# A decoder layer with top-2 experts: the table of expert slots built on chip instead of by indirect transfers

## The edit

The DRAM table, its scatters and the look-up of its cells are gone. Each token's slot is split into a lane (0 to 127) and a tile (one of 64: 8 experts of 8 tiles). VectorE builds one-hots of both for each choice, the tile's multiplied by the token number and by the gate; TensorE contracts them over the tokens, which gives for every lane and tile the token and the gate. VectorE adds these cells over the batches in SBUF. For batches 0 to 2 the one-hots are built in the next batch ahead of the state mask ("P"), and the product runs in its score loop, as a step of its own in the order of the units; for batch 3 both run at the end of the attention part. The expert part reads row numbers, destinations and gates of all experts from SBUF. `lane_hot` lies in `xn`, `tile_hot` in `xb`. A slot that overflows gets a tile number outside the range.

```diff
+def with_cells(b, steps):
+    steps = [(b, n) for n in steps]
+    at = steps.index((b, "Ab01")) + 1
+    return steps[:at] + [(b - 1, "cells")] + steps[at:] if b else steps
...
+            def expert_cells(b):
+                o = unit_is_free(pe, b, "cells")
+                for k in range(2):
+                    pe.wait_ge(lanes_hot, b * 2 + k + 1)
+                    pe.wait_ge(tiles_hot, b * 2 + k + 1)
+                    for t in range(NT):
+                        mm = pe.matmul(o[:, k * 2 * NS:(k + 1) * 2 * NS], lane_hot[:, t, k, :],
+                                       tile_hot[:, t, k].rearrange("p w s -> p (w s)"), start=t == 0, stop=t == NT - 1)
+                mm.then_inc(fills(b, "cells"), 1)
...
                     if n < NC * NT:
                         scores(n)
+                    if b and n == 1:
+                        expert_cells(b - 1)
                     if n >= 2:
                         values(n - 2)
...
                 mm.then_inc(fills(b, "pre"), 1)
+                if not more:
+                    expert_cells(b)
...
+            def lanes_one_hot(b, k):
+                dve.drain()
+                dve.wait_ge(rows_stored, b * 32 + 48)
+                shape = [P, NT, P]
+                dve.tensor_tensor(lane_hot[:, :, k], cv["lane"].unsqueeze(1).broadcast_to(shape),
+                                  lane[:, :, k:k + 1].broadcast_to(shape), ALU.is_equal).then_inc(lanes_hot, 1)
+
+            def tiles_one_hot(b, k):
+                shape = [P, NT, NS]
+                dve.drain()
+                dve.tensor_tensor(tile_hot[:, :, k, 1], cv["tile"].unsqueeze(1).broadcast_to(shape),
+                                  tile[:, :, k:k + 1].broadcast_to(shape), ALU.is_equal)
+                dve.drain()
+                dve.tensor_tensor(tile_hot[:, :, k, 0], tile_hot[:, :, k, 1], token[:].unsqueeze(2).broadcast_to(shape), ALU.mult)
+                dve.drain()
+                dve.tensor_tensor(tile_hot[:, :, k, 1], tile_hot[:, :, k, 1],
+                                  share[:, :, k:k + 1].broadcast_to(shape), ALU.mult).then_inc(tiles_hot, 1)
+
+            def one_hots(b):
+                for k in range(2):
+                    lanes_one_hot(b, k)
+                    tiles_one_hot(b, k)
+
+            def add_cells(b):
+                u = unit_is_full(dve, b, "cells")
+                dve.tensor_tensor(cells[:].rearrange("p k w s -> p (k w s)"), cells[:].rearrange("p k w s -> p (k w s)"),
+                                  u[:, 0:4 * NS], ALU.add).then_inc(drains(b, "cells"), 1)
...
+                if b:
+                    one_hots(b - 1)
                 u = unit_is_full(dve, b, "P")
...
+                    if b and n == 0:
+                        add_cells(b - 1)
...
-                gates(turn)
+                gates(b)
                 slots()
                 if not more:
+                    one_hots(b)
                     experts_slots()
...
                 mix(b, V)
-                if b:
-                    routed(b)
-                    for i in range(2 * NT):
-                        scatter(i)
                 mix(b, G)
...
-                if not more:
-                    routed(b + 1)
-                    for i in range(2 * NT):
-                        scatter(i)
-
-                    pool.wait_ge(scattered, B * 16 * 2 * NT)
-                    pool.sem_inc(route_free, 1)
...
             def fetch(e, k):
 
-                pool.wait_ge(at_ready, e + 1)
-                pool.sem_inc(pool_waited, 1)
-                for t in range(CT):
-                    pool.indirect_dma_start(cell[:, t, :], None, table,
-                                            bass.IndirectOffsetOnAxis(now_at[:, t:t + 1], 0)).then_inc(cell_loaded, 16)
-                pool.wait_ge(row_ready, e + 1)
-                pool.sem_inc(pool_waited, 1)
+                if e >= 2:
+                    for j in range(2):
+                        pool.wait_ge(rt_drained[j], e * 2 - 1)
                 for t in range(CT):
                     pool.indirect_dma_start(rows[k][:, t, :], None, tokens,
-                                            bass.IndirectOffsetOnAxis(row[k][:, t:t + 1], 0)).then_inc(rows_loaded[t // 2], 16)
+                                            bass.IndirectOffsetOnAxis(row[:, e, t:t + 1], 0)).then_inc(rows_loaded[k][t // 2], 16)
```

More of the change, by code:

```diff
@@ L32 @@
 CT = C // P
-REGION = 2 * C
-TABLE = NE * REGION + 2 * T
+NS = NE * CT
+AWAY = float(4 * NE * C)
 LN_EPS = 1e-5
@@ L85, in unit_order @@
         ahead = b + 1 < B
-        order += [(b, n) for n in HEAD_UNIT_STEPS + score_steps() + TAIL_UNIT_STEPS]
+        order += with_cells(b, HEAD_UNIT_STEPS + score_steps() + TAIL_UNIT_STEPS)
         order += [(b + 1, n) for n in FIRST_UNIT_STEPS if ahead] + [(b, "lg")]
         order += [(b + 1, n) for n in SECOND_UNIT_STEPS if ahead] + [(b, "pre")]
+    order += [(B - 1, "cells")]
     return order
@@ L110 @@
 for _n, _w in [("ident", P), ("pair", 32), ("slots", 2), ("before", P), *((f"spread{g}", P) for g in range(4)), ("heads", 32), ("iota", NE), ("token", NT), ("slot", CT),
-               ("region", NE), ("away", 2), ("second", 2), ("spare", CT), ("ones", P)]:
+               ("lane", P), ("tile", NS), ("spare", CT), ("ones", P)]:
     CONST[_n] = (_at, _at + _w)
@@ L135, in constants @@
     put("slot", np.arange(CT)[None] * P + p[:, None])
-    put("region", np.arange(NE)[None] * REGION)
-    put("away", NE * REGION + np.arange(2)[None] * T)
-    put("second", np.arange(2)[None] * C)
+    put("lane", np.arange(P)[None])
+    put("tile", np.arange(NS)[None] * P)
     put("spare", T + np.arange(CT)[None] * P + p[:, None])
@@ L147, in decoder_layer @@
     tokens = nc.dram_tensor("tokens", [T, D], F32).ap()
-    table = nc.dram_tensor("table", [TABLE, 2], F32).ap()
     with ExitStack() as stack:
@@ L155, in decoder_layer, with attention @@
         seen = stack.enter_context(nc.sbuf_tensor("seen", [P, NT + 1, 2 * NE], BF16))
-        e_at = stack.enter_context(nc.sbuf_tensor("e_at", [P, NE, CT], U32))
-        e_valid = stack.enter_context(nc.sbuf_tensor("e_valid", [P, NE, CT], F32))
-        attention(nc, unit, bank, cst, ones_bf, seen, e_at, e_valid, tokens, table, x, ctx, mask, const, vecs, mats,
+        row = stack.enter_context(nc.sbuf_tensor("row", [P, NE, CT], U32))
+        dest = stack.enter_context(nc.sbuf_tensor("dest", [P, NE, CT], U32))
+        gate = stack.enter_context(nc.sbuf_tensor("gate", [P, NE, CT], F32))
+        attention(nc, unit, bank, cst, ones_bf, seen, row, dest, gate, tokens, x, ctx, mask, const, vecs, mats,
                   maa_w1, maa_w2, dec_w1, dec_w2, Wq, bo, wg, out)
-        experts(nc, unit, bank, cst, e_at, e_valid, tokens, table, w_gate, w_down, out)
-def attention(nc, unit, bank, cst, ones_bf, seen, e_at, e_valid, tokens, table, x, ctx, mask, const, vecs, mats,
+        experts(nc, unit, bank, cst, row, dest, gate, tokens, w_gate, w_down, out)
+def attention(nc, unit, bank, cst, ones_bf, seen, row, dest, gate, tokens, x, ctx, mask, const, vecs, mats,
               maa_w1, maa_w2, dec_w1, dec_w2, Wq, bo, wg, out):
@@ L245, in attention @@
         rank8 = sb("rank8", [P, NT, 2, NE])
-        pick, rank, slot, away, over = (sb(n, [P, NT, 2]) for n in ("pick", "rank", "slot", "away", "over"))
-        slot_u = sb("slot_u", [P, NT, 2], U32)
+        pick, rank, over, steps, lane, tile, share = (
+            sb(n, [P, NT, 2]) for n in ("pick", "rank", "over", "steps", "lane", "tile", "share"))
         tot = sb("tot", [P, 2, NE])
         first_n, all_n = sb("first_n", [P, NE]), sb("all_n", [P, NE])
-        e_row, e_alt, e_first = (sb(n, [P, NE, CT]) for n in ("e_row", "e_alt", "e_first"))
+        not_first, nobody = (sb(n, [P, NE, CT]) for n in ("not_first", "nobody"))
+        cells = sb("cells", [P, 2, 2, NS])
+        lane_hot = xn[:].rearrange("p t (k l) -> p t k l", k=2)
+        tile_hot = xb[:].rearrange("p t (k w s) -> p t k w s", k=2, w=2)
         esum, gsum, token = (sb(n, [P, NT]) for n in ("esum", "gsum", "token"))
-        entry = sb("entry", [P, NT, 2, 2])
         loaded, mats_loaded = sem("weights_loaded"), sem("matrices_loaded")
@@ L274, in attention @@
         top_ready, et_ready, hot_ready = sem("top_ready"), sem("et_ready"), sem("hot_ready")
-        route_ready, route_free, scattered = sem("route_ready"), sem("route_free"), sem("scattered")
+        lanes_hot, tiles_hot = sem("lanes_one_hot"), sem("tiles_one_hot")
         waited = {e: sem(f"{e}_waited") for e in ("pe", "dve", "pool", "sp")}
@@ L396, in _ @@
             zeros = v_flat
-            sp.dma_start(table.rearrange("(p r) w -> p (r w)", p=P), zeros[:, 0:TABLE * 2 // P]).then_inc(rows_stored, 16)
             sp.dma_start(out[T:T + C].rearrange("(p r) d -> p (r d)", p=P), zeros[:, 0:C * D // P]).then_inc(rows_stored, 16)
@@ L416, in batch @@
                 sp.dma_start(tokens.rearrange("(b t p) d -> b p t d", b=B, p=P)[b], xn[:]).then_inc(rows_stored, 16)
```

(134 more changed lines are left out.)

## The computation

```python
gates = softmax(logits); idx1 = argmax(gates); idx2 = argmax(logits without idx1)
g1, g2 = (g1, g2) / clip(g1 + g2, 1e-9)
loc1 = cumsum(mask1) - mask1
loc2 = cumsum(mask2) - mask2 + sum(mask1)
keep1, keep2 = loc1_s < C, loc2_s < C
disp[idx * C + loc] += tokens * keep          # for both choices
eo = gelu(disp @ w_gate) @ w_down             # per expert
out = g1 * keep1 * eo[f1] + g2 * keep2 * eo[f2]
```

## The kernel as it stood

| | |
|---|---|
| time, median of 3 runs | 1183.42 us (1180.03 to 1193.21) |
| the profiled execution, its own time | 1173.1 us |
| its span | 1171.3 us |
| TensorE matmul busy | 959.8 us, 82% |
| VectorE busy | 675.3 us, 58% |
| ScalarE busy | 507.4 us, 43% |
| GpSimd busy | 416.2 us, 36% |
| TensorE busy in 60 to 720 us | 544.3 us |
| TensorE busy in 720 to 795 us | 17.79 us |
| TensorE busy in 795 to 1155 us | 357.06 us |
| granted TensorE clock in these three | 0.88 to 0.94, 0.56, 1.00 |

### Its profile

The page is one execution under the profiler, slowest core; times in us unless marked ns, Lnnn a source line. Parts: engine busy times, 40 slices in busy tenths (PEclk is TensorE's granted clock), DMA queues, the critical chain, the costliest instruction groups (busy, mean ns, idle before and its releaser), DMA issues. The chain is left out here.

```text
span 1171.3 us, 20944 instructions
## 1 busy us (share of the span) xinstructions
PE 959.8 (82%) x8787; PEld 737.4 (63%) x8787; DVE 675.3 (58%) x1282; ACT 507.4 (43%) x666; POOL 416.2 (36%) x307
## 2 busy tenths in 40 slices
PE   4888888888887888887888973048999999999995
PEld 3445566445675445675445753037998998989985
DVE  5764688865689945788945763024444444444440
ACT  2257742158551347441358430024445354354350
POOL 2110010540010720011710012566867767768314
PEclk9987998899989898997999995559999999999998
DMA  7000022000012000012000011231615425335113
GB/s 218 1 0 3 2 64 73 0 1 3 23 43 72 1 2 2 24 42 72 2 1 2 23 34 40 73 108 37 140 42 108 128 37 124 81 67 139 22 18 36
DMA packets 48931, 55.93 MB, mean 48 GB/s; under 512 B 7633, under 2 KB 44486, under 8 KB 48710
## 3 DMA queue, kind: packets, MB, share of 16 engines
q1 hardware_dynamic: 32454, 37.67, 10.3%
q0 software_dynamic: 16384, 16.92, 8.6%
HBM read 36.49 MB, written 18.09 MB: 47 GB/s over the span
## 5 line engine op out<-in xcount | busy, mean ns | idle before, releaser
L1452 POOL DMA_INDIRECT out<-added,now_dest x64 | 134.2, 2097 | 69.1 <-DVE added L1594 53.2
L1478 PE MATMUL unit<-dn_hi,hid_hi 128*128 128x256 f32 x512 | 146.6, 286 | 0.0
L1480 PE MATMUL unit<-dn_hi,hid_lo 128*128 128x256 f32 x512 | 144.9, 283 | 0.0
L1479 PE MATMUL unit<-dn_lo,hid_hi 128*128 128x256 f32 x512 | 144.9, 283 | 0.0
L1611 DVE TENSOR_TENSOR hid_lo<-wide,hid_hi 128x1024 fp32r<-128x1024 f32 x64 | 78.3, 1225 | 106.0 <-ACT hid_hi L1545 106.0
L1544 ACT ACTIVATE wide<-unit 128x1024 f32<-128x1024 f32 x64 | 65.8, 1029 | 122.2 <-PE unit L1470 117.8
L1468 PE MATMUL unit<-rows_hi,up_hi 128*128 128x512 f32 x256 | 100.9, 394 | 4.4 <-ACT hid_hi L1545 2.9
L1340 POOL MEMSET kf<- 128x1024 f32 x4 | 3.8, 952 | 274.1 <-PE bank L627 274.1
L1469 PE MATMUL unit<-rows_lo,up_hi 128*128 128x512 f32 x256 | 100.6, 393 | 0.0
L1470 PE MATMUL unit<-rows_hi,up_lo 128*128 128x512 f32 x256 | 100.4, 392 | 0.0
L430 PE MATMUL unit<-mixed,mat_t 128*128 128x512 f32 x192 | 92.6, 639 | 7.7 <-DVE kb L1115 4.2
(11 more groups left out here) (242 smaller groups left out, 2195.9 us busy)
## 6 DMA issues: line engine op xcount, KB each, us to landing
up_stage<-w_gate SPq DMA_DIRECT2D x8, 1024.0 KB, 5.6
dn_stage<-w_down SPq DMA_DIRECT2D x8, 1024.0 KB, 10.5
x_in<-x SPq DMA_DIRECT2D x4, 1024.0 KB, 5.5
out<-xb SPq DMA_DIRECT2D x4, 1024.0 KB, 4.5
tokens<-xn SPq DMA_DIRECT2D x4, 1024.0 KB, 4.6
decay<-mask SPq DMA_DIRECT2D x4, 616.0 KB, 4.3
q_wide<-mats SPq DMA_DIRECT2D x8, 256.0 KB, 6.8
out<-v_pad SPq DMA_DIRECT2D x1, 1024.0 KB, 7.2
```

The costliest lines, as they stand in the source:

```text
L1452: pool.indirect_dma_start(out, bass.IndirectOffsetOnAxis(now_dest[k][:, t:t + 1], 0), added[k][:, t, :], None, compute_op=ALU.add).then_in ...
L1478: pe.matmul(o, hi, dn_hi[k][:, f, :], start=f == 0 and t == 0, stop=False, skip_group_check=True)
L1479: pe.matmul(o, hi, dn_lo[k][:, f, :], start=False, stop=False, skip_group_check=True)
L1480: return pe.matmul(o, lo, dn_hi[k][:, f, :], start=False, stop=f == NF - 1, skip_group_check=True)
```

## Forecast, written ahead of the run

The prediction took the hand-over, where TensorE waits for a chain of GpSimd transfers, as the bound the change relieves: 24 us saved less 8 us in the batches, about 16 off 1183.4, so 1167 us, range 1155 to 1180.

## On the chip

The edit saved 2.7% of the run time.

| | before | after |
|---|---|---|
| time, median | 1181.72 us, 4 runs (1179.03 to 1193.21) | 1152.76 us, 4 runs (1150.26 to 1154.77) |
| ratio, 95% interval | | 0.9728 (0.9677 to 0.9778) |
| span of the profiled execution | 1171.3 us | 1150.6 us |
| TensorE matmul / VectorE busy | 959.8 / 675.3 us | 980.5 / 697.1 us |
| GpSimd busy | 416.2 us | 249.2 us |

By medians the kernel is 29 us faster; the interval of the ratio makes 26 to 38 us.

What follows compares the result with a forecast made beforehand.

Steps and rivals of the forecast that it cites:

- strongest counter-case: Batches 1 to 3: one-hots and cell products each stall the score pipeline fully, 7 to 8 us per batch, 1184 us; within 1%: 0.32.
- first step that failed: Hand-over from attention to experts: slots ready 12 us earlier, gathers another 13 us, less contention; about 24 us saved.
- estimated landing of the last scatter: End of attention: the last scatter leaves at 743.3 us and lands an estimated 2 us later, slots ready near 746.
- From the last scatter to the opening: Hand-over: slots ready near 734 us instead of near 746, 12 us saved.
- VectorE's chain: After the last rank product: 7 us one-hots, about 4 gates and slots, 2 last products, 1.5 sums; slots near 734 us.
- From the opening to the first product: Expert part's start: gathers need no look-up, 13 us saved; weight loads move forward too, contention costs 1 to 2 us.
- Inside the expert part: Expert part: filled by TensorE, so it keeps its length.
- second step that failed: Batches 1 to 3: one-hots and cell products cost 2.5 to 3 us a batch, 8 us in all.
- VectorE's wait for the attention state: Batches 1 to 3: mean 6.6 us wait for state products nearly filled by some 7 us of one-hots, perhaps 0.5 over.
- 0.25 us for an fp32 product of 256 columns: TensorE in batches 1 to 3: the unit time used to price sixteen fp32 128x128 cell products at 2 to 4 us.
- forecast 2 to 4 us: TensorE in batches 1 to 3: sixteen fp32 128x128 cell products each time, in a stretch of scores with little spare.

## Review

### Why the gain was nearly twice the forecast

**The main cause.** The change takes two chains of GpSimd transfers out of the serial hand-over from attention to the experts. One chain writes the table of expert slots (sixteen scatters), the other reads it back (the look-up). With the sixteen last scatters put back alone, the kernel took 1168.1 us, with the table look-up put back alone 1168.5, against 1152.8 with neither; with both put back its time was that of the kernel before, ratio 0.9998 (0.9969 to 1.0028). So these two account for the whole difference of 29 us, within that interval of about 3.5 us either way.

**The place was forecast rightly, the sum was not.** The prediction named the hand-over, the scatters and the look-up, and said that the row gathers would start where the expert part opens. They do, 0.8 us after the weight load. Its strongest counter-case was that VectorE's one-hots and TensorE's products of them (the cells, which replace the table's entries) stall the attention scores by 7 to 8 us in each of three batches. It did not come: without that work the kernel is 4 us faster by the medians.

**The first step that failed: the saving was put at 24 us and is 31.6.** It was summed up from the hand-over alone, with an estimated landing of the last scatter and with nothing for the expert part. Three terms, by the profiles before and after:
- *From the last scatter to the opening*, the prediction put an estimated 2 us of landing and left the rest of the way to the opening as it was. From the end of the last issue to the opening, the traces show 6.7 and 7.9 us in two profiles before, and 5.7 and 5.0 us in the two kernels with the scatters put back, against 0.4 us after VectorE's last operation in the changed kernel. In the two kernels with the scatters back the trace has the landing itself: 6.3 and 5.7 us after the start of the issue, and the part opens 0.3 us later. So from the last rank product (which gives each token its place in its expert) to the opening the time fell by 15.6 us (31.7 to 16.1), where 12 were forecast. VectorE's chain itself was priced nearly right: 15.4 us from the end of that product to the slots, forecast 14.4.
- *From the opening to the first product*, 13 us less 1 to 2 were forecast, 10.6 measured (30.7 to 20.1). Without the look-up the weights set this stretch: their load ends 9 us after it is issued, and 10.6 us later, after their split into high and low parts and that of the rows, the first product starts. So the size came near, though the prediction gave only contention as the reason.
- *Inside the expert part* the prediction put nothing, because TensorE fills it. That is so for all experts but the first. VectorE's wait for the second expert's table entries held up the low parts that the first expert's next products need: TensorE stood still for 2.9 us in the kernel before, and for 4.0 us with the look-up back alone. The stretch from the first product to the end fell by 5.4 us (389.6 to 384.2). Of this 3.8 us lie before the first transposes for the next expert: that wait of 2.9, and about 0.6 because TensorE's first products ran at half the clock (0.50 granted) for 4.8 us, and in the changed kernel for 3.6. The other 1.6 us lie at the very end. From the end of the last output scatter's issue 8.0 to 8.1 us pass in the four profiles of kernels with a look-up, and 6.4 us in the three without, so they go with the look-up; what makes them is not shown.

Together 15.6 + 10.6 + 5.4 = 31.6 us. The last output scatter before (span 1171.3 us) and after (span 1150.6 us):

```profile
1161.76 1.55 POOL L1452 DMA_INDIRECT out<-added,now_dest  x1 [0.30 <-issue]
```

```profile
1142.65 1.55 POOL L1478 DMA_INDIRECT out<-added,dest  x1 [0.30 <-issue]
```

**The second step that failed: the price of the one-hots and cell products in the batches was put at 8 us; the best values are 0 to 4.** Without them in the three batches the kernel took 1148.5 us, 4.2 less by the medians and nothing by the ratios to the kernel before; stage lengths taken off medians of one set make an estimated 2 us. None of these is clear of the noise. The kernel with both transfers put back, which keeps that work and lacks the scatters of the earlier batches, is even with the kernel before. Sum: 31.6 less 0 to 4 is 28 to 32; measured 29. VectorE's wait for the attention state was filled, as forecast, with little running over: in the last batch, batch 3, the one-hots ran from 612.6 to 619.8 us, and the state mask followed at 619.74 us, while the last state product had ended near 619.6.

The timeline of the changed kernel shows that stretch, and the cell products of batches 1 and 3 (line 544):

```profile
272.42 3.84 PE L544 MATMUL unit<-xb,xn 128*128 128x128 f32 x32
...
612.64 1.23 DVE L1074 TENSOR_TENSOR xn<-cst,lane 128x1024 f32<-128x1024 f32 x1
...
618.86 0.70 PE L602 MATMUL unit<-v_pad,mixed 128*32 128x32 f32 x57 [2.22 <-issue]
...
619.13 0.69 DVE L1086 TENSOR_TENSOR xb<-xb,share 128x512 f32<-128x512 f32 x1
...
619.74 1.22 DVE L1191 TENSOR_TENSOR dx<-unit,cst 128x1024 f32<-128x1024 f32 x1
...
624.56 4.80 PE L544 MATMUL unit<-xb,xn 128*128 128x128 f32 x32
```

Here lies a misreading that did no harm. The prediction took 0.25 us for an fp32 product of 256 columns from a row of 32 instructions in 8.07 us. But 16 cell products stand as x32 in the trace: an fp32 product is two instructions, so that row was 16 products at 0.50 us. The cells took 3.84 us where the clock was granted in full and 4.80 in batch 3, where 0.79 was granted: the top of the forecast 2 to 4 us and above it. One product of 128 columns takes 0.24 us at the full clock. The Trainium skill ("FP8 and Floating Point Precision", section TensorE Precision Notes) says that true FP32 takes four passes through the array; at 128 columns a pass, taken at one column a cycle and 2.4 GHz, that is an estimated 0.21 us, and the trace nearly agrees. Part of the time was idle before: at this place in batch 3, TensorE waited twice for ScalarE in the kernel before, 1.2 us each, and once in the changed one. How the rest was taken up was not tried.

### What to carry to other kernels

Price a hand-over between two parts from the last issue on the old side to the first issue on the new one, in the trace, not by an estimated landing: here the time after the last scatter was issued was 5.0 to 7.9 us, where 2 were estimated. When a wait is taken from an engine that works in order, look at what stood behind that wait, also in a stage that another engine seems to fill: the first expert lost about 4 us to a preparation meant for the second. Such a stall can cost more than its length: with the look-up back alone TensorE waited 4.0 us, and its products then ran at about half the clock for 3.5 us, another 1.7 us. And one profile of a kernel whose executions spread by a per cent is one draw; lengths of the later stages from two profiles of the same kernel held to 1.7 us, where the attention part as a whole moved by six.

### What the runs showed of the hardware

An indirect transfer of 128 entries of 8 bytes kept GpSimd busy for 0.95 us in most cases, with a gap of 0.30, one after the other: sixteen take 20 us. The gathers of 128 rows of 1 KB took the same 0.95 us in most cases, but up to 2.9 us for the first ones of a chain. A chain of gathers of 8-byte entries into SBUF landed 2.2 to 2.4 us after the issue of its last one had started. The last of sixteen scatters into DRAM landed 6.3 and 5.7 us after the start of its issue, in the two kernels with the scatters put back; the first of the chain landed after 4.3 us in one of them, so part of the time builds up along the chain. The Trainium skill ("DMA: Bandwidth & Descriptors", section "Anatomy of one DMA — SWDGE (gpsimd) path") says that the fixed cost of a transfer is mostly the wait for the receipt of its writes, heaviest for HBM. The order of the numbers agrees with it, but the runs don't show how much of a landing is the receipt.
